# Decoder layer on one core: scratch write in sixteen parts on ScalarE's queue, a reordered pass in the mixing loop, a new beginning, and two normalizations moved to ScalarE

## The diff under test

The scratch is written in sixteen parts from ACT's queue, one every fourth step from step 12 to step 72, in place of one transfer on SP's queue. In the mixing loop POOL's lo pass of group g waits until the pairs of g+1 are formed, and DVE forms pairs three groups ahead in place of two. The two normalizations of the attention part, DVE operations before, are ACT activations with a scale and a shift; DVE computes the shift, and a second semaphore hands the normalized rows to the skip product. At the beginning three of POOL's constants are set after the first normalization, the weights for queries and keys are split earlier, and the rows of the second batch are loaded by themselves. The last batch's order of skip products and transposes is changed.

```diff
+ROW_PARTS = 16
...
-    EPI_END = {19: ("oT", 0), 20: ("wo", 0), 21: ("oT", 1), 22: ("wo", 1), 26: ("vT", 0), 27: ("sk", 0),
-               28: ("vT", 1), 29: ("sk", 1)}
+    EPI_END = {19: ("oT", 0), 20: ("wo", 0), 21: ("oT", 1), 22: ("wo", 1), 26: ("vT", 0), 27: ("vT", 1),
+               28: ("sk", 0), 29: ("sk", 1)}
...
# SP
+                sp.dma_start(X[:, TT:2 * TT], x_tiles[:, TT:2 * TT]).then_inc(s_x[1], 16)
                 sp.wait_ge(s_wload[2], 16)
-                sp.dma_start(X[:, TT:], x_tiles[:, TT:]).then_inc(s_x[1], 16)
+                sp.dma_start(X[:, 2 * TT:], x_tiles[:, 2 * TT:]).then_inc(s_x[2], 16)
...
-                    if m == 3:
-                        sp.wait_ge(s_klo, 1)
-                        sp.dma_start(t_rows[:, :, 0:2 * T_PAD],
-                                     k_halves.rearrange("g h w -> g (h w)").unsqueeze(1).to_broadcast([XG, P, 2 * T_PAD])
-                                     ).then_inc(s_rows, 16)
...
# POOL
-                pool.memset(v_lo[:], 0.0)
                 written(pool.memset(units[:], C_SCALE))
-                written(pool.memset(bias_rows[2 * DH:, :], 0.0))
-                pool.memset(stack[3 * DH:3 * DH + 1, :, 1], MAX_SCALE).then_inc(s_const, 1)
-                pool.wait_ge(s_const, 1)
+
+                def rest_of_constants():
+                    pool.wait_ge(s_xn, TT)
+                    written(pool.memset(v_lo[:], 0.0))
+                    written(pool.memset(bias_rows[2 * DH:, :], 0.0))
+                    pool.memset(stack[3 * DH:3 * DH + 1, :, 1], MAX_SCALE).then_inc(s_const, 1)
+                    pool.wait_ge(s_const, 1)
...
                         power(ve, rstd, s_var, s_rstd, b)
+                        if b == 0:
+                            rest_of_constants()
...
# ACT
+                def write_rows(n):
+                    if n == 0:
+                        act.wait_ge(s_klo, 1)
+                    of = slice(n * P // ROW_PARTS, (n + 1) * P // ROW_PARTS)
+                    act.dma_start(t_rows[:, of, 0:2 * T_PAD],
+                                  k_halves.rearrange("g h w -> g (h w)").unsqueeze(1).to_broadcast(
+                                      [XG, P // ROW_PARTS, 2 * T_PAD])).then_inc(s_rows, 16)
...
+                def first_norm(b, t):
+                    if t == 0:
+                        act.wait_ge(s_shift, b + 1)
+                    if b:
+                        product(act, "xT", b - 1, t)
+                    nc.scalar.activation(xn[:, t, :], X[:, b * TT + t, :], ACT.Identity, bias=shift[:, t:t + 1],
+                                         scale=rstd[:, t:t + 1]).then_inc(s_xn, 1)
+
+                def second_norm(b, t):
+                    if t == 0:
+                        act.wait_ge(s_shift2, b + 1)
+                    if b:
+                        product(act, "vT", b - 1, t)
+                        act.wait_ge(s_vn, (b - 1) * TT + t + 1)
+                    nc.scalar.activation(xn2[:, t, :], X[:, b * TT + t, :], ACT.Identity, bias=shift2[:, t:t + 1],
+                                         scale=rstd2[:, t:t + 1]).then_inc(s_xn2, 1)
...
                 halves_of_weights(0, wc_hi, wc32, WC_SCALE)
+                halves_of_weights(1, wqk_hi, wqk32, WD_SCALE)
+                bias_high()
...
+                    for t, at in enumerate((-24, -23)):
+                        b = plan.batch(m, at)
+                        if b is not None:
+                            first_norm(b, t)
+                    for t in range(TT):
+                        for b in plan.after(m, "wo", 1, 3 + t):
+                            second_norm(b, t)
...
+                    if m % 4 == 0 and 0 <= m // 4 - 3 < ROW_PARTS:
+                        write_rows(m // 4 - 3)
...
# DVE, attention part
-                    nc.vector.tensor_scalar(xn[:, t, :], tile_of(b, t), mv[:, t, 0:1], rstd[:, t:t + 1],
-                                            ALU.subtract, ALU.mult).then_inc(s_xn, 1)
+                def shifts(b, mv_, rstd_, shift_, waited, done):
+                    dve.wait_ge(waited, b + 1)
+                    nc.vector.scalar_tensor_tensor(out=shift_[:], in0=mv_[:, :, 0], scalar=-1.0, in1=rstd_[:],
+                                                   op0=ALU.mult, op1=ALU.mult).then_inc(done, 1)
...
-                    written(nc.vector.tensor_scalar(xn2[:, t, :], tile_of(b, t), mv2[:, t, 0:1], rstd2[:, t:t + 1],
-                                                    ALU.subtract, ALU.mult))
+                    dve.wait_ge(s_xn2, b * TT + t + 1)
...
+                    b = plan.batch(m, -25)
+                    if b is not None:
+                        if b:
+                            dve.wait_ge(s_xn, b * TT)
+                        shifts(b, mv, rstd, shift, s_rstd, s_shift)
+                    for b in plan.after(m, "wo", 1, 3):
+                        if b:
+                            dve.wait_ge(s_xn2, b * TT)
+                        shifts(b, mv2, rstd2, shift2, s_rstd2, s_shift2)
...
# POOL and DVE, mixing part
                         pool.wait_ge(s_kvhi, g + 1)
+                        pool.wait_ge(s_kv, min(g + 2, XG))
...
                     pairs(1)
+                    pairs(2)
                     for g in range(XG - 1):
-                        if g + 2 < XG:
-                            pairs(g + 2)
+                        if g + 3 < XG:
+                            pairs(g + 3)
```

More of the change, by code:

```diff
@@ L193, in attention @@
         rstd, rstd2 = (sb(f"rstd_{n}", [P, TT], F32) for n in (1, 2))
+        shift, shift2 = (sb(f"minus_mean_rstd_{n}", [P, TT], F32) for n in (1, 2))
         xn, xn2 = (sb(f"xn_{n}", [P, TT, D], F32) for n in (1, 2))
@@ L230, in chunks @@
             return bank(kind, b, i)[:].rearrange("p (c t) -> p c t", c=KC)
-        s_x = [sem("x_first_loaded"), sem("x_rest_loaded")]
+        s_x = [sem(f"x_loaded_{n}") for n in ("first", "second", "rest")]
         s_tab, s_small, s_bias = sem("tables_loaded"), sem("small_loaded"), sem("bias_loaded")
@@ L244, in attention @@
         s_rstd, s_rstd2 = sem("rstd_ready_1"), sem("rstd_ready_2")
+        s_shift, s_shift2 = sem("shift_ready_1"), sem("shift_ready_2")
+        s_xn2 = sem("normed_2")
         s_d = sem("vector_step")
@@ L582, in vT_copy @@
                     if b == B // 2 and t == 0:
-                        act.wait_ge(s_rows, 16)
+                        act.wait_ge(s_rows, 16 * ROW_PARTS)
                     nc.scalar.activation(vT[:, :, b, t * P:(t + 1) * P], chunks("vT", b, t), ACT.Copy,
                                          scale=KV_SCALE).then_inc(s_vT, 1)
+                def first_norm(b, t):
[13 more added lines that the diff above has]
+                                         scale=rstd2[:, t:t + 1]).then_inc(s_xn2, 1)
                 high = {"xT": xT_high, "qk": qk_high, "v": v_high, "oT": oT_high, "vT": vT_copy}
@@ L590, in _ @@
                 halves_of_weights(0, wc_hi, wc32, WC_SCALE)
+                halves_of_weights(1, wqk_hi, wqk32, WD_SCALE)
+                bias_high()
                 for m in steps:
                     if m == -17:
-                        halves_of_weights(1, wqk_hi, wqk32, WD_SCALE)
-                        bias_high()
                         halves_of_weights(2, wv_hi, wv32, WD_SCALE)
@@ L645, in moments @@
                 def moments(b, t):
-                    if t == 0 and b < 2:
+                    if t == 0 and b < 3:
                         dve.wait_ge(s_x[b], 16)
                     return nc.vector.bn_stats(stats[:, t, :], tile_of(b, t))
[L650 to L654, removed]
-                    nc.vector.tensor_scalar(xn[:, t, :], tile_of(b, t), mv[:, t, 0:1], rstd[:, t:t + 1],
-                                            ALU.subtract, ALU.mult).then_inc(s_xn, 1)
+                def shifts(b, mv_, rstd_, shift_, waited, done):
+                    dve.wait_ge(waited, b + 1)
+                    nc.vector.scalar_tensor_tensor(out=shift_[:], in0=mv_[:, :, 0], scalar=-1.0, in1=rstd_[:],
+                                                   op0=ALU.mult, op1=ALU.mult).then_inc(done, 1)
                 def xT_low(b, t):
@@ L730, in attention_moments, with skip_product @@
                     return nc.vector.bn_stats(stats2[:, t, :], tile_of(b, t))
-                def second_norm(b, t):
-                    dve.wait_ge(s_rstd2, b + 1)
+                def skip_product(b, t):
                     if b:
                         product(dve, "sk", b - 1, t)
-                        product(dve, "vT", b - 1, t)
                     elif t == 0:
                         dve.wait_ge(s_small, 32)
-                    written(nc.vector.tensor_scalar(xn2[:, t, :], tile_of(b, t), mv2[:, t, 0:1], rstd2[:, t:t + 1],
-                                                    ALU.subtract, ALU.mult))
+                    dve.wait_ge(s_xn2, b * TT + t + 1)
                     if t == 0:
@@ L762, in norms @@
                     for t in range(TT):
```

(9 more changed lines are left out.)

## What the kernel has to compute

```python
def _layernorm(x): return (x - mean(x)) / sqrt(var(x) + 1e-5)
# x: (8, 256, 512) f32
def attn(x):                               # 16 heads of 32
    C = x @ W_c + b_c                      # 512 -> 128
    C = concat([rotary(C[..., :64]), C[..., 64:]], -1)
    q, k, v = split(C @ W_d + b_d, 3)      # 128 -> 3 * 512
    p = softmax(einsum('bqhd,bkhd->bhqk', q, k) / sqrt(32))
    return einsum('bhqk,bkhd->bqhd', p, v).reshape(b, s, 512) @ W_o + b_o
def xattn(v, k, bias, x1, x2):             # x1 = x2 = ctx; channels in 32 groups of 8
    kv = v[:, :, :, None, :] * x2[:, :, None, :, :]            # 8 x 8 pairs a group
    y = causal_convolution(kv, k) + kv * bias                  # one filter of 512 taps a group
    return einsum('bhijl,bhil->bhjl', y, x1)
def ffn(x):                                # 4-bit weights with a scale per block of 32
    return (gelu(x @ Wg.T) * (x @ Wu.T)) @ Wd.T                # 512 -> 4096 -> 512
x = x + attn(_layernorm(x))
x = x + xattn(_layernorm(x), k, fside, ctx, ctx)
x = x + ffn(_layernorm(x))
```

## Baseline

| what | value |
|---|---|
| time, median of 3 (lowest to highest) | 1742.01 us (1735.13 to 1742.65) |
| profiled execution: its time, its span | 1740.31 us, 1738.4 us |
| busy PE, DVE, ACT, POOL over the span | 1508.1, 1255.2, 577.5, 329.6 us |
| first scores of the attention part | at 36.3 us |
| first pairs of the mixing part | at 399.4 us |
| 32 pair products: shortest, median, longest | 2284, 3858, 6129 ns |
| stretch 70 to 100 us: row maxima done; DMA engines busy; granted PE clock | none; 0.97 to 0.98; 0.50 |
| stretch 200 to 300 us: PE, DVE, ACT, POOL busy | 86.81, 93.20, 70.26, 62.49 us |
| stretch 520 to 560 us: PE, DVE busy; granted PE clock | 32.19, 40.00 us; 1.00 |

### Its profile

The page is one execution under the profiler, slowest core; times in us unless marked ns, Lnnn a source line. Parts: engine busy times, 40 slices in busy tenths (PEclk is TensorE's granted clock), DMA queues, the critical chain, the costliest instruction groups (busy, mean ns, idle before and its releaser), DMA issues.

```text
span 1738.4 us, 22782 instructions
## 1 busy us (share of the span) xinstructions
PE 1508.1 (87%) x8624; PEld 747.6 (43%) x8624; DVE 1255.2 (72%) x1785; ACT 577.5 (33%) x896; POOL 329.6 (19%) x209
## 2 busy tenths in 40 slices
PE   3237888867888876788999999999999999999998
PEld 2225666543333334343444444444444444444443
DVE  4338999857999999866758568478477487586544
ACT  2336777742222221333223223232233233232221
POOL 2225666654544541000000000000000000000000
PEclk9768999997999997899999999999999999999999
DMA  6773443304111110201101002002011011000001
GB/s 226 175 179 111 120 141 104 105 22 109 32 35 31 31 31 1 73 0 37 37 1 48 26 1 71 4 11 62 0 35 39 2 37 37 1 1 1 25 25 49
DMA packets 59976, 90.16 MB, mean 52 GB/s; under 512 B 4660, under 2 KB 37940, under 8 KB 59352
## 3 DMA queue, kind: packets, MB, share of 16 engines
q1 hardware_dynamic: 56816, 80.25, 16.3%
q10 hardware_dynamic: 3048, 8.41, 1.5%
HBM read 61.31 MB, written 27.26 MB: 51 GB/s over the span
## 4 chain that ended last, share of the span: by engine, by line
PE 53%; DVE 5%; ACT 1%; issue 0%; DVEq 0%; ACTq 0%
PE ff_p_gate L1267 18%; PE ff_p_down L1283 17%; PE ff_p_up L1267 17%; DVE ff_w_lo L1166 1%; DVE ff_hidden L1394 0%; DVE ff_gated L1391 0%; DVE weights L854 0%; DVE ctx_transposed L1370 0%; DVE ff_tanh_arg L1386 0%; DVE ff_hidden_lo L1399 0%; ACT ff_hidden_hi L1340 0%; ACT ff_tanh L1337 0%; DVE sign_bits L843 0%; DVE ff_stats L882 0%; DVE ff_cubic L1385 0%
## 5 line engine op out<-in xcount | busy, mean ns | idle before, releaser
L1267 PE MATMUL ff_p_gate<-ctx_transposed,norm_t 128*128 128x512 f16 x1024 | 308.8, 383 | 9.0 <-DVE ff_w_lo L1166 5.4
L1267 PE MATMUL ff_p_up<-ctx_transposed,norm_t 128*128 128x512 f16 x1024 | 305.1, 380 | 0.2 <-DVE ff_hidden L1394 0.2
L979 PE MATMUL p_conv<-pairs_hi,toeplitz_halves 128*128 128x512 f16 x640 | 197.0, 382 | 54.3 <-issue 42.0
L1283 PE MATMUL ff_p_down<-norm_t,ff_hidden_hi 128*128 128x512 f16 x512 | 194.7, 380 | 3.2 <-DVE residual L1364 3.0
L1267 PE MATMUL ff_p_gate<-ctx_transposed,ff_w_lo 128*128 128x512 f16 x512 | 196.4, 384 | 0.0
L1283 PE MATMUL ff_p_down<-ff_w_lo,ff_hidden_hi 128*128 128x512 f16 x512 | 194.8, 380 | 0.0
L1283 PE MATMUL ff_p_down<-norm_t,ff_hidden_lo 128*128 128x512 f16 x512 | 194.7, 380 | 0.0
L1267 PE MATMUL ff_p_up<-ctx_transposed,ff_w_lo 128*128 128x512 f16 x512 | 194.0, 379 | 0.0
L1332 ACT ACTIVATE ff_cubic<-ff_p_gate 128x512 f32<-128x512 f32 x128 | 76.3, 596 | 349.0 <-PE ff_p_gate L1267 349.0
L1385 DVE TENSOR_SCALAR ff_cubic<-ff_cubic 128x512 f32<-128x512 f32 x128 | 54.5, 426 | 184.8 <-ACT ff_cubic L1332 184.3
L343 POOL TENSOR_TENSOR p_lo<-p,p_hi 128x512 f16<-128x512 f32 x128 | 152.9, 1199 | 164.2 <-ACT p_hi L572 163.8
(11 more groups left out here) (145 smaller groups left out, 2480.7 us busy)
## 6 DMA issues: line engine op xcount, KB each, us to landing
qk_rows<-qk SPq DMA_DIRECT2D x96, 128.0 KB, 2.0
qk_stacked<-qk_rows SPq DMA_DIRECT2D x64, 192.0 KB, 2.7
codes<-packed SPq DMA_DIRECT2D x16, 768.0 KB
code_scales<-scales SPq DMA_DIRECT2D x16, 768.0 KB
toeplitz_rows<-norm_t SPq DMA_DIRECT2D x1, 10240.0 KB, 54.2
toeplitz_halves<-toeplitz_rows SPq DMA_DIRECT2D x32, 256.0 KB, 3.1
ctx_natural<-ctx_natural_in ACTq DMA_DIRECT2D x8, 512.0 KB, 3.7
ctx_transposed<-ctx_t ACTq DMA_DIRECT2D x4, 1024.0 KB, 6.4
```

Of the source, the lines that this page charges most:

```text
L979: last = nc.tensor.matmul(pY[r][:, c * PAIRS:(c + 1) * PAIRS], toe[:, g % TR, half, cols], v_[:, g % KR, pairs_of], start=(n == 0), stop=( ...
L1267: last = nc.tensor.matmul(bank[:], w[:, r, hc // 2, third, e, cols], x_[:, q, e, tokens], start=(m == 0), stop=(m == 11))
L1283: last = nc.tensor.matmul(pD[t][:], h_[:, k % 2, tile], w[:, r, hc // 2, 2, hc % 2, :], start=(hc == 0 and m == 0), stop=(hc == HC - 1 and ...
```

## Measured

New time over old: 0.9499, so faster.

The changed kernel takes 1653.42 us (median of 4, 1652.52 to 1655.41), the kernel before 1742.33 us in the same runs: a ratio of 0.9499, 95% interval 0.9471 to 0.9527, or 88.9 us less. The profiled execution has a span of 1651.2 us against 1738.4, 87.2 us less.

| stretch | before, us | after, us | saved, us |
|---|---|---|---|
| start to first scores | 36.3 | 32.7 | 3.6 |
| first scores to first pairs (the heads) | 363.1 | 324.4 | 38.7 |
| first pairs to first product added back (the mixing loop and its end) | 277.4 | 232.5 | 44.9 |
| the rest (feed-forward part) | 1061.6 | 1061.6 | 0.0 |

What follows compares the result with a forecast made beforehand. Bounds: one 50.1 us wait for row maxima with DVE otherwise nearly gapless in attention, and DVE's pace in the mixing loop, its pairs slowed by POOL. 34 + 41 + 12 + 5 = 92, so 1742 - 92 = 1650 us, range 1622 to 1682.

Steps and rivals of the forecast that it cites:

- scratch write cut up: Attention part: sixteen parts on another queue over 60 steps turn the 50.1 us stall into 16 us of delays, giving 34 us.
- lo pass and lead in the mixing loop: Mixing loop: lo pass moves behind sums and weighing, a group takes 6.8 us at most, not 8.47; 48 us, counted as 41.
- normalizations on ACT: Attention part: 32 operations near 1.05 us leave DVE, some 33 us; with PE 87% busy and ACT taking them on, 12 us.
- new beginning and end: Start and end of the kernel: the new beginning and end give 5 us.
- three engines nearly tie: Mixing loop: PE needs about 6.5 us a group, close to the new pace, so 41 us is counted, not 48.
- 1 us of delay for each part: Attention part: each of the sixteen scratch parts delays by about 1 us, 16 us in all, set against the 50.1 us stall.
- The strongest other side: Whole kernel: parts and context loads hold small transfers 3.4 us and more, ACT blocks, lo pass slows sums; 1755 us; slower 0.01.

## Review

### Why the prediction was right, and where its reasons were not

1650 us (1622 to 1682) was forecast and 1653.42 us measured. That the sum came so close is in part luck: two of its terms were too small, and one that was far too large made up for it. Of the 87.2 us between the two traces, 44.9 lie in the mixing loop with its end and 38.7 in the heads, the stretch from the first scores to the first pairs.

| term | forecast, us | measured, us | by |
|---|---|---|---|
| scratch write cut up | 34 | 38.9 (37.4 by the time) | the edit alone on the kernel before |
| lo pass and lead in the mixing loop | 41 | 44.9 | the two traces, first pairs to first product added back |
| normalizations on ACT | 12 | no gain: 1648.63 us without the move, 1653.42 with it | the move undone |
| new beginning and end | 5 | 3.6 to the first scores; without the move 7.4, of which 3.7 are left at the first pairs | the traces |

**The main cause, first half: POOL's lo pass no longer runs into DVE's pair products (44.9 us).** The forecast read this from one pair product, which ended 2.15 us after the lo pass, as if DVE stood still until POOL was done. The trace of the kernel before bears it out: all 30 pair products that met a lo pass ended 2.14 to 2.15 us after it, though they took 3.73, 3.86 or 6.13 us by when they began (start us, us, what; then the passes they met, the first line being two passes):

```profile
407.81 6.13 DVE L1007 TENSOR_TENSOR pairs<-norm_t,ctx_transposed 128x2048 f32<-128x2048 f32 x1 [3.95 <-POOL pairs_lo L997]
418.45 3.73 DVE L1007 TENSOR_TENSOR pairs<-norm_t,ctx_transposed 128x2048 f32<-128x2048 f32 x1
```

```profile
403.68 8.12 POOL L997 TENSOR_TENSOR pairs_lo<-pairs,pairs_hi 128x2048 f16<-128x2048 f32 x2 [4.76 <-ACT pairs_hi L991]
415.96 4.07 POOL L997 TENSOR_TENSOR pairs_lo<-pairs,pairs_hi 128x2048 f16<-128x2048 f32 x1 [4.17 <-ACT pairs_hi L991]
```

The changed kernel shows pairs of 2.28 us in place of 3.86 and groups of 6.65 us in place of 8.24. With POOL's wait alone taken out again, pairs went to 3.85 us, groups to 8.24 us and the time to 1695.04 us, 41.6 above: nearly all of the loop's gain hangs on that wait. The earlier pairs (three groups ahead) are needed beside it: with two groups the time was 1672.03 us, since DVE then waited for PE in every second group.

The forecast worked out 48 us and counted 41, because it saw three engines nearly tie, PE among them at 6.5 us a group. That discount was too large by 3.9 us. PE kept up: DVE's weighing never waited for it, and from the first weighing to the last the loop took 206.9 us in place of 254.7, 47.8 less. Of these 3.0 were given back ahead of the first weighing, where DVE now forms four pair products in place of three. Nor was there a third engine in the tie: POOL was busy 24.50 us of 40. (The forecast's 8.47 us for a group before the change adds up durations that overlap by a little; the trace has 8.24. Its 6.86 errs by as much, so the difference holds.)

The Trainium skill (SBUF — State Buffer, "Who interferes with whom") says that a DVE instruction with two SBUF inputs contends with a GpSimd instruction that reads SBUF. The same page ("SBUF: two separate sides") says that whichever of the two starts first has the shared pair of ports for its whole instruction and the other fully blocks. The runs agree: the pair product, with both inputs in SBUF, took 3.85 us against a lo pass that had started first and 2.28 us without; the sums (one input, 2.27 and 2.28 us) and the weighing (one input in PSUM, 2.34 and 2.34) did not change when the lo pass was moved onto them.

**Second half: the scratch of 10 MB was cut into sixteen parts, four steps apart (38.9 us).** In the kernel before, the transposed scores once waited 50.1 us for the row maxima. The forecast had the maxima behind the scratch on SP's queue. SP's timeline in the kernel before, with ACT's writing of the maxima, shows that there was one more link (start us, us, what):

```profile
55.25 0.67 SPq L319 DMA_DIRECT2D toeplitz_rows<-norm_t  x1
59.00 38.73 SPq L302 DMA_DIRECT2D qk_rows<-qk  x3
110.59 0.79 SPq L306 DMA_DIRECT2D qk_stacked<-qk_rows  x2
111.42 0.69 SPq L293 DMA_DIRECT2D qk_stacked<-minus_max_rows  x1
```

```profile
60.97 0.27 ACT L560 ACTIVATE minus_max_rows<-p_scores 8x128 f16<-8x128 bf16 x1 [0.44 <-PE p_scores L427]
```

The maxima were there at 61.24 us and were issued only at 111.42. SP first writes the next queries and keys to DRAM and waits for them before it reads them back, and it was this write that stood behind the scratch, which took 54.2 us to land. Whether sending the maxima ahead of that exchange would have spared the stall too was not tried.

The parts alone, on the kernel before, took 37.4 us off (1702.06 against 1739.47). The estimate of 1 us of delay for each part (16 us) was only a little too high: 38.9 of the 50.1 us reached the end of the heads, so 11.2 came back, and the short waits for the maxima, 18.3 us where 5.3 stood beside the long one before, fit that.

The reason given for it was half right. The forecast said that the small transfers pass between the parts because these are on another queue and spread over 60 steps. With the parts put on SP's queue the kernel took 1656.41 us, which can't be told from 1653.42; with one transfer of 10 MB on ACT's queue it took 1677.80 us and waited up to 19.1 us for a single set of row maxima. Cutting and spreading the transfer is what removes the stall. For a transfer in one piece the stall was smaller on the other queue, but that transfer also began nine steps later than in the kernel before, so the queue's own share isn't shown. Which of the two, the cut or the spacing, counts for more wasn't tried: all parts at once were not run.

**The step that failed is the normalizations.** 33 us of DVE work were to leave an engine that was nearly gapless, and 12 us were counted. Undoing the move gave 1648.63 us, no worse than with it. The traces with and without the move, from 40 to 300 us, show where it went.

- The work was overstated. The 33 us come from 1.05 us an operation, and about half of that was standing still: one that met no pass of POOL took 0.54 us, one that began together with a pass took 1.43 us and ended 0.28 us after it. Of the 24.8 us taken off DVE, 24 x 0.54 = 13.0 were work, by this estimate, and 11.8 waiting for POOL.
- The waiting stayed behind. The 12 shifts, two numbers a lane, cost 9.8 us where 12 x 0.16 = 1.9 would do without POOL, and the skip products 3.7 us more. Both have their inputs in SBUF and ran against POOL's passes. That is 7.9 + 3.7 = 11.6 us, about the 11.8 that the normalizations had stood still.
- DVE's busy time still fell, from 219.7 to 208.2 us, but its wait for ACT's half of the values rose from 2.6 to 13.4 us while ACT had 18.7 us more to do. That the one comes of the other is argued from these two traces and not tested.
- At the start the first normalization on ACT queued behind the split of weights and biases, began at 11.45 us in place of 7.79, and moved the first scores from 28.9 to 32.7 us. The heads behind them took 324.4 us with the move and 327.9 without, but with the same attention code they took 325.8 and 327.0 us in two other executions, so that little of these 3.5 us can be called a gain.

What bounds the heads now, with DVE at 84.26, PE at 88.94 and ACT at 78.97 us of 100, no run settles.

**The strongest other side**, 1755 us by the parts holding the small transfers and the lo pass slowing the sums, did not come: the waits for the row maxima were 3.5 us at the longest, and the sums kept their 2.28 us.

### What to carry to other kernels

When one engine's instruction ends a fixed time after another engine's, whenever it began, suspect that it was standing still: move the other behind work that does not clash, and give the loop the lead that this needs (here 18.6 of 41.6 us hung on it). Cut a bulk transfer and spread it over the steps before asking which queue it goes on. Busy time moved from one engine to another counts only at what the instruction takes undisturbed, after the helper instructions that it brings, and after a look at what the receiving engine had to do at that moment: the standing still in it can stay behind with whatever comes next.

### What was not expected of the hardware

- A DVE instruction on 128 x 2 numbers with both inputs in SBUF took 817 ns on average among POOL's passes of 1.16 us, and 0.16 us alone: its size did not set its price there. The normalization, with one tensor in SBUF and a scale and a mean for each lane, was held up too: 1.43 us in place of 0.54.
- The queue on which parts of 640 KB were issued made no difference that can be told (1656.41 against 1653.42 us), although the row maxima stood right behind them. The Trainium skill (DMA: Bandwidth & Descriptors, "Issuing engines are not separate DMA queues") says that transfers issued by different engines run on the same 16 DMA engines and interleave; the runs agree: with the 10 MB on ACT's queue the DMA engines were 0.99 to 1.02 busy and the small transfers on SP's queue were waited for up to 19.1 us. On one queue it had been 50.1 us, though from another step of the program.
